# The first layer of an edge network in a graph kernel: one f32 matmul on 128 rows in place of three bf16 matmuls

## What was changed

The attributes lie once in SBUF, in f32, at partitions 0 to 23 of a tile of 128 partitions; the other 104 partitions are set to 1.0 once, ahead of the loop. The weights stay f32 in a tile of 128 rows, of which rows 24 to 127 are zero. `hidden` is one f32 matmul of 128 rows and 512 columns. The subtractions on VectorE, the pack on ScalarE, their tiles and their semaphores are gone, and TensorE waits for the loads of the attributes itself. The attributes in DRAM have 24 rows instead of 88.

```diff
-        w_in, o = cut(node_mem, o, [PA, P])
-        w_in3, o = cut(node_mem, o, [PA, 3, P], bf16)
+        w_in, o = cut(node_mem, o, [P, P])
...
-        attrs_t = stage_xT[0:PA, 0:2 * G * P].rearrange("p (b n) -> p b n", b=2)
+        attrs_t = stage_xT[:, 0:2 * G * P].rearrange("p (b n) -> p b n", b=2)
...
-                    sp.dma_start(attrs_t[A_AT[0]:PA, gb, j * P:(j + 1) * P], attrs[:, ds(chunks[j] * P, P)]
+                    sp.dma_start(attrs_t[0:F, gb, j * P:(j + 1) * P], attrs[:, ds(chunks[j] * P, P)]
                                  ).then_inc(at_ready[gb], 16)
...
-            pack_attrs(0)
             one_hot_nodes(0)
             one_hot_nodes(1)
 
             def body0(ahead):
                 for j in range(STEPS):
                     silu(j % 2)
-                    pack_attrs(1 - j % 2)
...
+            v.memset(attrs_t[:], 1.0)
...
-                if make is not None and attrs_too:
-                    attr_rest(j % 2, 1, A_AT[1])
...
-                if make is not None and attrs_too:
-                    attr_rest(j % 2, 2, A_AT[2])
...
-            for gb in range(2):
-                for n in (1, 2):
-                    attr_rest(gb, n, A_AT[n])
...
             def hidden(gb):
 
-                pe.wait_ge(ab_ready, 1)
-                pe.sem_inc(ab_ready, -1)
-                for s in range(3):
-                    last = t.matmul(ps[:, HID + gb * BANK:HID + (gb + 1) * BANK], w_in3[:, s, :],
-                                    attrs_b[:, gb, :], start=(s == 0), stop=(s == 2))
-                last.then_inc(hid_mm, 1)
+                pe.wait_ge(at_ready[gb], 16 * G)
+                pe.sem_inc(at_ready[gb], -(16 * G))
+                t.matmul(ps[:, HID + gb * BANK:HID + (gb + 1) * BANK], w_in[:], attrs_t[:, gb, :], start=True, stop=True
+                         ).then_inc(hid_mm, 1)
```

More of the change, by code:

```diff
@@ L35 @@
 TG = 5
-A_AT = (32, 64, 96)
-PA = A_AT[2] + F
 PL = 65
@@ L154, in gnn @@
         stage_xT, o = cut(node_mem, o, [P, 2 * TG * P])
-        attrs_b, o = cut(node_mem, o, [PA, 2, G * P], bf16)
         t12, o = cut(node_mem, o, [P, 2 * G * D])
@@ L205, in gnn @@
         wrow = c_cmp[0:1].rearrange("p a n -> p (a n)").bitcast(f32)
-        w_rest = t12[0:PA, 0:2 * P].rearrange("p (s n) -> p s n", s=2)
         att_prod = t12[:, 2 * P:2 * P + H * C]
@@ L303, in gnn @@
         bd_free = sem("bd_free")
-        chain_a = sem("chain_a")
-        parts_a = sem("parts_a")
-        ab_ready = sem("ab_ready")
         chain_s = sem("chain_s")
@@ L385, in _ @@
             n = 0
-            for dst, s in (*((w_in[r:r + F8, 0:D], w_rad1) for r in A_AT),
-                           *((w_in[r + F8:r + F, D:2 * D], w_sph1) for r in A_AT),
+            for dst, s in ((w_in[0:F8, 0:D], w_rad1),
+                           (w_in[F8:F, D:2 * D], w_sph1),
                            (b_in[0:D, :], b_rad1.rearrange("(d a) -> d a", a=1)),
@@ L583, in silu @@
                              bias=b_in[:, 0:1]).then_inc(hs_ready, 1)
[L585 to L588, removed]
             act.wait_ge(weights_in, 16 * N_WEIGHTS)
@@ L715, in _ @@
             v.memset(w_in[:], 0.0)
-            v.memset(attrs_t[:], 0.0)
             v.memset(b_out[:], 0.0)
@@ L785, in _ @@
             dve.wait_ge(weights_in, 16 * N_WEIGHTS)
[L786 to L789, removed]
             link(v.tensor_tensor(b_part[:, 0, :], b_out2[:, 0, :], b_out2[:, 1, :], ALU.add))
@@ L882, in _, with step0 @@
             dve.sem_inc(parts_ready, 1)
-            def step0(gi, slot, j, make=None, finish=True, chain_on=True,
-                      attrs_too=True):
+            def step0(gi, slot, j, make=None, finish=True, chain_on=True):
                 b = WQ + (j % 2) * BANK
@@ L941, in step0 @@
                                         dl_e[:, ds(make * BODY + jn * G + i, 1)], None, ALU.is_equal)
[L943 to L952, removed]
-            for gb in range(2):
-                for n in (1, 2):
-                    attr_rest(gb, n, A_AT[n])
             dve.sem_inc(oh_free, STEPS)
             dve.sem_inc(wq_free, 2)
-            step0(None, None, STEPS - 1, make=0, finish=False, chain_on=False, attrs_too=False)
+            step0(None, None, STEPS - 1, make=0, finish=False, chain_on=False)
             for j in range(1, STEPS):
@@ L1288, in _ @@
             edge_weights(STEPS - 1, tiles[-G:])
-            pe.wait_ge(ab_ready, 1)
-            pe.sem_inc(ab_ready, -1)
+            pe.wait_ge(at_ready[0], 16 * G)
+            pe.sem_inc(at_ready[0], -(16 * G))
             for j in range(3):
@@ L1405, in _ @@
             last.then_inc(o_mm, 1)
-N_WEIGHTS = 28
+N_WEIGHTS = 24
 def kernel(**inputs):
@@ L1422 @@
     a = {k: np.ascontiguousarray(v) for k, v in inputs.items()}
-    attrs = np.zeros((PA - A_AT[0], EP), a["edge_attr_8"].dtype)
-    for r in A_AT:
-        attrs[r - A_AT[0]:][:F8, :E] = a["edge_attr_8"].T
-        attrs[r - A_AT[0]:][F8:F, :E] = a["edge_attr_16"].T
+    attrs = np.zeros((F, EP), a["edge_attr_8"].dtype)
+    attrs[:F8, :E] = a["edge_attr_8"].T
+    attrs[F8:, :E] = a["edge_attr_16"].T
     arrays = {"x": a["x"], "src_rows": rows(a["src"], 0), "dst_rows": rows(a["dst"], DST_PAD),
```

## The program it belongs to

```python
# 3125 nodes of 64 features, 103125 edges sorted by dst
w_ij = silu(edge_attr_8 @ W_rad1 + b_rad1) @ W_rad2 + b_rad2
w_ij = w_ij + silu(edge_attr_16 @ W_sph1 + b_sph1) @ W_sph2 + b_sph2
q_i, k_j, v_j = (x @ Wq)[dst], (x @ Wk)[src], (x @ Wv)[src]      # as 8 heads of 8
alpha = (q_i * w_ij * k_j).sum(-1) / sqrt(8) * edge_weight
x = layernorm(x + segment_sum(alpha * v_j, dst) / 32)
...   # then two dense graph attention layers on x, with src and dst, and a layernorm
```

## The kernel as it stood

| | |
|---|---|
| time, median of 3 runs | 2897.57 us (2895.62 to 2900.46) |
| profiled execution | 2900.8 us, span 2899.0 us |
| granted TensorE clock, mean of the span | 0.688 of full speed |
| busy TensorE / its weight loads | 2006.8 us (69%) / 1162.5 us (40%) |
| busy VectorE | 2133.7 us (74%) |
| busy ScalarE | 1574.0 us (54%) |
| busy GpSimd | 1729.9 us (60%) |

### One profiled run, no edit

The page is one execution under the profiler, slowest core; times in us unless marked ns, Lnnn a source line. Parts: engine busy times, 40 slices in busy tenths (PEclk is TensorE's granted clock), DMA queues, the critical chain, the costliest instruction groups (busy, mean ns, idle before and its releaser), DMA issues. The chain is left out here.

```text
span 2899.0 us, 49544 instructions
## 1 busy us (share of the span) xinstructions
PE 2006.8 (69%) x11558; PEld 1162.5 (40%) x11560; DVE 2133.7 (74%) x4538; ACT 1574.0 (54%) x2754; POOL 1729.9 (60%) x1309
## 2 busy tenths in 40 slices
PE   5465566558888889898899863666666736666666
PEld 3233333336666667676677651111111211111112
DVE  4544444438888888888888867888888588888874
ACT  1133333345555555555555423778877647777784
POOL 7588200007777777777777003777777547777774
PEclk6555555557676666667766655888777967878787
DMA  2355444433333333333333251111111201111000
GB/s 57 100 199 209 182 174 167 182 145 111 111 110 110 107 109 110 109 110 108 110 110 110 59 212 47 79 80 80 80 80 73 86 0 80 80 79 80 0 0 11
DMA packets 148480, 293.24 MB, mean 101 GB/s; under 512 B 35082, under 2 KB 112554, under 8 KB 139930
## 3 DMA queue, kind: packets, MB, share of 16 engines
q1 hardware_dynamic: 120250, 234.39, 22.0%
q0 software_dynamic: 28128, 57.66, 7.2%
HBM read 204.08 MB, written 87.86 MB: 101 GB/s over the span
## 5 line engine op out<-in xcount | busy, mean ns | idle before, releaser
L495 POOL DMA_INDIRECT edge_mem<-table,edge_mem x832 | 906.0, 1089 | 610.7 <-DVEq L905 338.7
L536 POOL TENSOR_TENSOR node_mem<-node_mem 128x896 f32<-128x896 f32 x350 | 726.4, 2086 | 197.8 <-ACT node_mem L629 142.7
L1064 DVE SCALAR_TENSOR_TENSOR node_mem<-ps,edge_mem 128x448 f32<-128x448 f32 x700 | 409.5, 621 | 165.2 <-ACT ps L638 109.0
L638 ACT ACTIVATE ps<-node_mem 128x448 f32<-128x448 f32 x700 | 435.9, 623 | 167.9 <-POOL node_mem L536 93.3
L629 ACT ACTIVATE node_mem<-node_mem 128x448 f32<-128x448 f32 x700 | 458.0, 655 | 0.0
L1039 DVE SCALAR_TENSOR_TENSOR ps<-edge_mem,node_mem,ps 128x448 f32<-128x448 f32 x672 | 416.7, 686 | 0.0
L1336 PE MATMUL ps<-node_mem 128*64 128x448 f32 x700 | 288.1, 697 | 179.4 <-DVE node_mem L1064 140.1
L1336 PE MATMUL ps<-node_mem,x 128*64 128x448 f32 x700 | 281.1, 686 | 175.0 <-DVE node_mem L1064 134.2
L1246 PE MATMUL ps<-edge_mem,node_mem 128*128 x2496 | 303.4, 225 | 91.9 <-PEq L1239 86.4
L1217 PE MATMUL ps<-node_mem 128*128 128x100 bf16 x1612 | 248.2, 274 | 161.9 <-issue 155.7
L568 ACT COPY edge_mem<-ps 128x400 f32<-128x400 f32 x416 | 169.9, 533 | 336.8 <-PE ps L1217 336.8
(11 more groups left out here) (223 smaller groups left out, 2570.2 us busy)
## 6 DMA issues: line engine op xcount, KB each, us to landing
c_dram<-edge_mem SPq DMA_DIRECT2D x52, 1600.0 KB, 5.7
edge_mem<-c_dram SPq DMA_DIRECT2D x14, 5600.0 KB, 15.9
node_mem<-attrs SPq DMA_DIRECT2D x836, 44.0 KB
node_mem<-ds_dram SPq DMA_DIRECT2D x104, 256.0 KB
edge_mem<-table,edge_mem POOLq DMA_INDIRECT x832
table<-edge_mem SPq DMA_DIRECT2D x5, 320.0 KB, 3.9
x<-x SPq DMA_DIRECT2D x1, 768.0 KB
out<-edge_mem SPq DMA_DIRECT2D x1, 768.0 KB
```

The source lines that it names most:

```text
L495: g.indirect_dma_start(ring[:, i % RING, :], None, table, bass.IndirectOffsetOnAxis(src_e[:, i:i + 1], 0)).then_inc(g_sem[q % 4], 16)
L536: g.tensor_tensor(t_s[:, k % 3, :, :], t_s[:, k % 3, :, :], n_s[:, bb % 2, :, :], ALU.subtract).then_inc(sub_done, 1)
L638: a.activation(e_ps(k)[:, h, :], t_s[:, k % 3, h, :], ACT.Exp, bias=as02[:, h, hi:hi + 1], scale=0.8).then_inc(exp_done, 1)
L1064: v.scalar_tensor_tensor(by_win(p_s[:, k % 2, h, :]), by_win(e_ps(k)[:, h, :]), BIG, cblk[bb % NS3][:, :, hi, :], ALU.min, ALU.mult).then_ ...
```

## A guess before measuring

TensorE was taken to become the edge loop's bound at 4.8 us a step; 208 steps saving 0.33 us give 69 us, with the head 72 us, so 2827 us, range 2780 to 2890.

## Timing with the edit

Faster: a run takes 5.2% less time than it did.

The kernel takes 2748.69 us (median of 4 runs, 2744.4 to 2749.66) against 2899.02 us before on the same chip (4 runs, 2895.62 to 2901.44): a ratio of 0.948, 95% interval 0.946 to 0.950.

A forecast was written before the change was run, and what follows sets the result against it.

The forecast's parts named there:

- Where the time would change: Only the edge loop, from 630.6 us to the node phase at 1706.3 us, 208 steps of four slots, would change.
- VectorE falls to 3.1 us of work a step and leaves the path: In each edge-loop step, 1.38 us of subtractions leave VectorE, which falls to about 3.1 us and stops bounding the step.
- The failed step of the sum: In each edge-loop step, TensorE needs 4.8 us and becomes the bound with few waits, so a step saves 0.33 us.
- the higher clock: In the edge loop, a denser TensorE may be granted more than 0.69 clock, bringing the time near the gather floor.
- The second failed step: After the ring fills, 704 gathers take 950 us; the loop hardly ends before about 1600 us, gain 105 us.
- a condition for gathers that quicken: The edge loop's gather floor holds unless gathers quicken with a less busy VectorE; no size given.
- The head of the loop: Four subtractions ahead of the edge loop go, 3.1 us, raising the gain from 69 to 72 us.
- The way to the other side: In the edge loop, clock falls towards 0.5, f32 matmul about 2.0 us, step about 5.4, kernel 2955 us; slower: chance 0.11.
- Size of the f32 exchange itself: In each edge-loop step, three bf16 matmuls of 1.22 us go and one f32 matmul taken as 1.5 us comes.

## Afterwards

### Why the prediction was right in direction and too small

**The main cause of the measured outcome** is the work that left VectorE and ScalarE: the two subtractions and the pack of the attributes in every step. With the three bf16 matmuls kept and only that work out of the loop the kernel took 2745.5 us, the same as the changed kernel's 2748.7; with only the matmul exchanged and that work kept it took 2895.5 us, against 2898.7 before. In the first two the gathers end the loop, which alone would make the times alike, but the steps ahead of that were alike too, 4.26 and 4.3 us. With the subtractions put back into the changed kernel on a tile that nobody reads, and no pack, it took 2841.0 us. So of the 147 us between 2895.5 and 2748.7, some 92 us come back with VectorE's subtractions alone. About 55 us are left for the rest of the old path, the pack on ScalarE and the waits that hung on it; no run takes these apart. (In the kernel with only the matmul exchanged 88 rows of attributes are still loaded where the changed one loads 24; loading 88 cost nothing when the subtractions and the pack were out.)

**Where the time would change**: right. All but 2 us of it lies before the node phase, which begins at 1557.4 instead of 1706.3 us.

**VectorE falls to 3.1 us of work a step and leaves the path**: right; it is busy 434.7 of 600 us at 4.3 us a step, which is 3.1 us.

**The failed step of the sum: "TensorE then needs 4.5 - 1.2 + 1.5 = 4.8 us" a step.** The sum took TensorE's old work of a step, 4.5 us, took off the three bf16 matmuls and put on 1.5 us for the f32 one. A step took 4.3 us up to 1350 us, with TensorE busy 4.03 us of it, 93%. Every term was priced at the old clock of 0.70, while 0.93 was granted. The 1.5 us were right at about the old clock: with only the matmul exchanged the f32 matmul cost 1.52 us a step at 0.74. In the changed kernel it cost 1.21 us, and the untouched second layer fell from 1.46 to 1.15 us. At 2.4 GHz the f32 matmul took 1.08 us, at 1.2 GHz 2.02 us. The prediction had named the higher clock as possible and left it out of the sum. Two things moved the clock: with the bf16 matmuls kept and the old work gone it was 0.82, with only the matmul exchanged 0.74, in the changed kernel, which does both, 0.93. By what rule stays open. The Trainium skill, in "TensorE: Matmul & The Clock Gate", section "What's actually happening", says that the clock is gated by how busy TensorE has been. The rise agrees with it in direction (busy 87% of the time at 0.70 before, 93% at 0.93 after), but with the same matmul on 24 rows TensorE was busy 100% of the 600 us and was granted 0.50: there the measurement decides.

**The second failed step: a floor from the gathers "whatever VectorE does"**, 950 us for the 704 gathers that are left when the ring of prefetched rows is full, and a gain of 105 us at most. The floor is real. The loop ends 9.6 us after the last gather starts, where 115 us lay between them before, and with three slots gathered in a step instead of four the kernel took 2717.5 us. But its height depends on VectorE. Between 800 and 1400 us a gather took 1.046 us in the kernel before, 0.986 us in the changed one, 1.141 us with the subtractions back; from the first start to the last the 704 took 947, 904 and 996 us. A gather that begins while a subtraction runs waits for its end: with the subtractions back, 220 of 416 did so and took 1.31 us, against 0.95 us beside an idle VectorE. The prediction kept a condition for gathers that quicken and gave it no number, and its range ended at 2780 us because of that.

**The head of the loop**: 3.1 us of subtractions ahead of the first step were booked as gain and brought none. VectorE's first multiplication came at 638.9 us before and at 639.7 us after; VectorE's last instruction of the counts came 2.7 us later in the run after (622.0 against 619.3 us), and why it did stays open.

**The way to the other side**, a clock that falls towards 0.5, was priced at 2.0 us for the f32 matmul, 5.4 us a step and 2955 us. It did not occur with 128 rows. It did with the matmul on 24 rows: 2.07 us, 5.2 us a step and 2914.5 us. So the prediction named the danger, but not what kept it off, the idle rows.

**Size of the f32 exchange itself**: nothing to speak of, 3 us with the old work kept (2895.5 against 2898.7 us). It let the old work go; it did not gain by itself.

### What to carry to other kernels

When an engine's work is taken away, price the other engines' terms again at the state that they will then be in: here TensorE's clock and the gathers on GpSimd both changed because VectorE and ScalarE had less to do. A stream that is prefetched far ahead hides its own rate until the loop becomes faster; compare the two rates per step (here 4.3 against 5.16 us) and subtract the head start before booking a saving per step for the whole loop. And look at the granted clock before trimming a matmul's rows: here the one on 24 rows was not cheaper than the one padded with zero weights (2.07 and 2.02 us at 1.2 GHz), and the kernel with it was 166 us slower.

### What the runs showed of the hardware that was not expected

- With a 24-row f32 matmul in each step TensorE ran at the 1.2 GHz level (0.50) for the whole loop although it was busy 600.00 of 600 us between 800 and 1400 us; the same matmul padded to 128 rows against zero weights ran at 0.93, 166 us faster in all. The padding's values, 1.0 or 0.0, made no difference (2748.7 and 2745.2 us).
- A gather of 128 rows on GpSimd took 0.94 us at its shortest and up to 1.46 us when it began beside one of VectorE's 512-column subtractions of two SBUF operands; 218 of 220 such gathers ended 0.81 to 0.84 us after the subtraction did. Beside an operation that reads PSUM it took 0.945 us. Two such subtractions a step raised the mean from 0.986 to 1.141 us.
- A 512-column f32 matmul on 128 rows took 1.08 us at 2.4 GHz and 2.02 us at 1.2 GHz; that on 24 rows 2.07 us at 1.2 GHz, no less.
